# An attention's row maxima: which queue brings them, when, and in which order the sets run

## What was changed

The three parts of a set's maxima are no longer sent by GpSimd in six DMAs after the whole split. SyncE sends each part in one DMA, for both halves of the partitions, as soon as GpSimd has made it. The maxima of set 0 are issued by SyncE ahead of the second chunk's loads in A2, and in A3 between the loads of the first two sets and those of the other six; those of the later sets follow the loads. ScalarE copies the maxima of set 0 before it waits for the stores of the queries and keys. The sets of A2 run as three short, four long, one short.

```diff
--- before.py
+++ after.py
@@ -92,7 +92,10 @@
         self.qwidth = min(nq, CH)
         self.kpb = CH // self.qwidth
         self.otiles = self.qwidth // P
-        self.sets = [(unit, qc) for qc in range(nq // self.qwidth) for unit in range(units)]
+        self.sets = [(unit, 0) for unit in range(units)]
+        if causal:
+
+            self.sets[-1:-1] = [(unit, 1) for unit in range(units)]
 
 
         self.blocks = []
@@ -141,7 +144,7 @@
 
         parts = 2 * NCH
         return {"p1": parts, "rest": parts, "parts": parts, "neg": len(A2.sets), "mturn": len(A2.sets),
-                "msplit": len(A2.sets), "mcopy": len(A2.sets), "pad": 1}.get(what, NT) if self.name == "a3" else 0
+                "msplit": 3 * len(A2.sets), "mcopy": len(A2.sets), "pad": 1}.get(what, NT) if self.name == "a3" else 0
 
     def pieces_by(self, k):
 
@@ -411,7 +414,7 @@
         def loaded(a, i):
 
             if a.causal:
-                return [("a2_ld0", 64)] if i == 0 else [("a2_ld1", 64)] if i < a.units else [("a2_ld2", 64)]
+                return [("a2_ld0" if i == 0 else f"a2_ld{1 + a.sets[i][1]}", 64)]
             return [("a3_ld0", 64)] if i == 0 else [("a3_ld1", 64)] if i == 1 else [("a3_ld2", 128)]
 
         def stores_done(engine, a, chunk=None):
@@ -462,6 +465,8 @@
                         load(0, 0, DUOS, c, tok(c), "a2_ld0")
                         load(0, DUOS, a.duos, c, tok(c), "a2_ld1")
                     else:
+
+                        maxima_transfers(sp, a, 0)
                         load(0, 0, a.duos, c, tok(c), "a2_ld2")
             else:
                 for unit in range(ROPE_UNITS):
@@ -469,32 +474,38 @@
                 stores_done(sp, a)
                 for m in range(a.maps):
                     load(m, 0, DUOS, 0, slice(0, SEQ), f"a3_ld{m}")
+                maxima_transfers(sp, a, 0)
                 for m in range(a.maps):
                     load(m, DUOS, HEADS // HALVES, 0, slice(0, SEQ), "a3_ld2")
 
-        def maxima_transfers(pool, a):
-            for i, (unit, qc) in enumerate(a.sets):
-
+        def maxima_transfers(sp, a, i):
+
+
+            unit, qc = a.sets[i]
+            at = a.duo(unit, 0)
+            for p in range(3):
+                sp.wait_ge(s("att_msplit"), a.after("msplit") + 3 * i + p + 1)
+                r = a.max_row + p
+                sp.dma_start(q_stack(a, qc)[r:r + HALF + 1:HALF, at:at + DUOS, :].rearrange("h n (q t) -> h (n q) t", t=P),
+                             mpart[0:a.mrows, i % 2, p, :]
+                             ).then_inc(s(f"{a.name}_mld{i % 2}"), 16)
+
+        def split_maxima(pool, a):
+            for i in range(len(a.sets)):
                 pool.wait_ge(s("att_mcopy"), a.after("mcopy") + i + 1)
                 if i >= 2:
-                    pool.wait_ge(s(f"{a.name}_mld{i % 2}"), 16 * 6 * (i // 2))
+                    pool.wait_ge(s(f"{a.name}_mld{i % 2}"), 16 * 3 * (i // 2))
                 src, part, left = mturned[0:a.mrows], mpart[0:a.mrows, i % 2], mrest[0:a.mrows]
-                steps = 3 * (a.after("msplit") + i)
-                pool.tensor_copy(part[:, 0, :], src).then_inc(s("max_step"), 1)
-                pool.wait_ge(s("max_step"), steps + 1)
-                pool.tensor_tensor(left, src, part[:, 0, :], ALU.subtract).then_inc(s("max_step"), 1)
-                pool.wait_ge(s("max_step"), steps + 2)
-                pool.tensor_copy(part[:, 1, :], left).then_inc(s("max_step"), 1)
-                pool.wait_ge(s("max_step"), steps + 3)
+                made, lefts = a.after("msplit") + 3 * i, a.after("mcopy") + i
+                pool.tensor_copy(part[:, 0, :], src).then_inc(s("att_msplit"), 1)
+                pool.wait_ge(s("att_msplit"), made + 1)
+                pool.tensor_tensor(left, src, part[:, 0, :], ALU.subtract).then_inc(s("max_left"), 1)
+                pool.wait_ge(s("max_left"), lefts + 1)
+                pool.tensor_copy(part[:, 1, :], left).then_inc(s("att_msplit"), 1)
+                pool.wait_ge(s("att_msplit"), made + 2)
                 pool.tensor_tensor(part[:, 2, :], left, part[:, 1, :], ALU.subtract).then_inc(s("att_msplit"), 1)
-                pool.wait_ge(s("att_msplit"), a.after("msplit") + i + 1)
-                at = a.duo(unit, 0)
-                for half in range(HALVES):
-                    rows = slice(half * DUOS * a.otiles, (half + 1) * DUOS * a.otiles)
-                    for p in range(3):
-                        r = HALF * half + a.max_row + p
-                        pool.dma_start(q_stack(a, qc)[r:r + 1, at:at + DUOS, :].rearrange("r n (q t) -> r (n q) t", t=P),
-                                       mpart[rows, i % 2, p, :]).then_inc(s(f"{a.name}_mld{i % 2}"), 16)
+                if i + 1 < len(a.sets):
+                    pool.wait_ge(s("att_msplit"), made + 3)
 
         @block.sync
         def _(sp):
@@ -544,6 +555,8 @@
             sp.dma_start(arr(9)[0:E, 0:SEQ], gates1.rearrange("e t k -> e (t k)")).then_inc(s("ld_gater"), 16)
 
             attention_transfers(sp, A2, qd2, kd2)
+            for i in range(1, len(A2.sets)):
+                maxima_transfers(sp, A2, i)
 
 
             sp.wait_ge(s("a2_pv"), len(A2.blocks))
@@ -558,6 +571,8 @@
             sp.wait_ge(s("g_used"), NCH * 2 * E)
             sp.dma_start(own_place("rope"), rope_own_in).then_inc(s("ld_rope"), 16)
             attention_transfers(sp, A3, qd3, kd3)
+            for i in range(1, len(A3.sets)):
+                maxima_transfers(sp, A3, i)
 
             sp.wait_ge(s("own_done"), 1)
             sp.dma_start(out.rearrange("(t p) d -> p t d", p=P), x_own[:, 0:OT, :]).then_inc(s("st_out"), 16)
@@ -637,7 +652,7 @@
                 b, duo = divmod(k, DUOS)
                 i, unit, qc, kt, f = a.blocks[b]
                 if duo == 0 and b in a.starts:
-                    pe.wait_ge(s(f"{n}_mld{i % 2}"), 16 * 6 * (i // 2 + 1))
+                    pe.wait_ge(s(f"{n}_mld{i % 2}"), 16 * 3 * (i // 2 + 1))
                 use = ("score", k)
                 buffer_free(use)
                 diag = a.causal and kt >= TPC * qc
@@ -1048,11 +1063,11 @@
             def copy_max(i):
                 act.wait_ge(s("att_mturn"), a.after("mturn") + i + 1)
                 if i:
-                    act.wait_ge(s("att_msplit"), a.after("msplit") + i)
+                    act.wait_ge(s("att_msplit"), a.after("msplit") + 3 * i)
                 act.activation(mturned[0:a.mrows], ps[0:a.mrows, TURN_BANK, 0:P], ACT.Copy).then_inc(s("att_mcopy"), 1)
 
+            copy_max(0)
             stores_done(act, a)
-            copy_max(0)
             for k in range(len(a.rows_beside)):
                 if k < a.nsteps:
                     f = a.blocks[k // DUOS][-1]
@@ -1733,7 +1748,7 @@
             for c in range(NCH):
                 rsqrt(var_made(LN["in0"], NCH) + c, slice(TPC * c, TPC * (c + 1)))
             rsqrts("a1", "y1", "b1", "a2")
-            maxima_transfers(pool, A2)
+            split_maxima(pool, A2)
             rsqrts("b2")
 
             rsqrts("a3")
@@ -1744,7 +1759,7 @@
                 for i, op in enumerate((ALU.subtract, ALU.add)):
                     pool.tensor_tensor(rotated(2 * n + i), arr(n % 2)[:, 2 * i * CH:2 * i * CH + rope_width(n)],
                                        arr(n % 2)[:, (2 * i + 1) * CH:(2 * i + 1) * CH + rope_width(n)], op).then_inc(s("roped"), 1)
-            maxima_transfers(pool, A3)
+            split_maxima(pool, A3)
             rsqrt(var_made(len(LN), 0), slice(0, OT + 1))
```

## The program it belongs to

```python
# block 2: causal attention with ALiBi, 16 heads of 8, 1024 tokens
q, k, v = (to_heads(t) for t in jnp.split(jnp.einsum('ble,fe->blf', x, w_in), 3, axis=-1))
scores = jnp.einsum('bhqd,bhkd->bhqk', q, k) * scale + alibi_bias(H, L)[None]
ctx = jnp.einsum('bhqk,bhkd->bhqd', jax.nn.softmax(scores, axis=-1), v)
...
# block 3: differential attention, two softmax maps, 16 heads of 2 x 8, rotary q and k, not causal
attn1 = jnp.einsum('bhid,bhjd->bhij', q1, k1) * scale
attn2 = jnp.einsum('bhid,bhjd->bhij', q2, k2) * scale
probs = jax.nn.softmax(attn1, axis=-1) - lam * jax.nn.softmax(attn2, axis=-1)
out = jnp.einsum('bhij,bhjd->bhid', probs, v)
```

## Baseline

| what | value |
|---|---|
| time, median of 3 runs | 663.43 us (659.47 to 665.59) |
| the profiled execution's own time | 657.08 us |
| its span, slowest core (core 4) | 655.3 us |
| spans of the 8 cores | 644.2 to 655.3 us |
| busy on that core: TensorE, VectorE, ScalarE, GpSimd | 477.7, 387.2, 242.3, 107.7 us |
| sets of A2, first exponentials' scores to the end | about 224 to 361 us |
| sets of A3 | about 533 to 637 us |
| GpSimd's DMA issues of maxima (L496) | 96, busy 49.7 us |
| chain that ended last: `DMA qs<-mpart`, `POOL qs L496` | 4% and 4% of the span |

### Its profile

How to read it: one execution, slowest core, us unless ns; L and a number is a source line. 1 busy time by engine, 2 the same in 40 slices (tenths; PEclk the granted TensorE clock), 3 DMA queues, 4 the chain that set the end, 5 groups by cost and what they waited for, 6 DMA issues and landing times.

```text
span 655.3 us, 8720 instructions; the slowest of 8 cores (644.2 to 655.3 us)
## 1 busy us (share of the span) xinstructions
PE 477.7 (73%) x3380; PEld 224.3 (34%) x3380; DVE 387.2 (59%) x785; ACT 242.3 (37%) x362; POOL 107.7 (16%) x196
## 2 busy tenths in 40 slices
PE   2923756759662289898879699999746549989774
PEld 2411423347231144433323454444323212323222
DVE  4898464644553278877720455555595648989303
ACT  3510332220030045566666222222134016777652
POOL 1022111110100134220220100000031202524300
PEclk9956578768975579999987879999976557999777
DMA  8400003906038600000000625000017930000000
GB/s 218 112 1 0 1 0 59 277 2 107 26 114 179 93 2 5 3 1 3 2 3 1 199 54 180 0 1 0 17 39 235 159 49 2 3 1 2 3 2 8
DMA packets 26192, 35.39 MB, mean 54 GB/s; under 512 B 5134, under 2 KB 19158, under 8 KB 25870
## 3 DMA queue, kind: packets, MB, share of 16 engines
q1 hardware_dynamic: 23078, 34.67, 22.3%
q0 software_dynamic: 3072, 0.16, 0.3%
HBM read 27.39 MB, written 7.27 MB: 53 GB/s over the span
## 4 chain that ended last, share of the span: by engine, by line
PE 42%; DVE 21%; issue 10%; DMA 9%; POOL 8%; ACT 7%; SPq 2%; POOLq 0%; ACTq 0%; DVEq 0%
PE ps L666 6%; DVE mcol L1241 5%; PE ps L903 4%; PE ps L912 4%; PE ps L914 4%; PE ps L648 4%; DMA qs<-mpart 4%; POOL qs L496 4%; ACT work L1063 4%; PE ps L623 2%; DVE stats L1302 2%; DMA kd<-work 2%; DVE xn L1313 2%; DMA work<-gates 1%; PE ps L786 1%
## 5 line engine op out<-in xcount | busy, mean ns | idle before, releaser
L1241 DVE TENSOR_REDUCE mcol<-ps 128x2 f32<-128x1024 f32 (+3 forms) x160 | 163.5, 1061 | 63.5 <-PE ps L607 34.9
L1063 ACT ACTIVATE work<-ps 128x1024 f32<-128x1024 f32 (+3 forms) x160 | 142.0, 897 | 117.1 <-PE ps L648 65.9
L666 PE MATMUL ps<-work 128*32 128x256 f32 (+2 forms) x1216 | 96.9, 395 | 2.2 <-ACT xn L1045 1.7
L648 PE MATMUL ps<-qs,ks 51*128 51x256 bf16 (+2 forms) x448 | 63.3, 329 | 40.6 <-DMA qs<-mpart 32.4
L623 PE MATMUL ps<-ks,qs 48*128 48x512 bf16 (+4 forms) x320 | 63.0, 399 | 17.8 <-DVE mcol L1241 7.3
L1715 POOL TENSOR_TENSOR rstd<-var,mhalf 128x4 f32<-128x4 f32 (+1 forms) x21 | 21.7, 1034 | 277.7 <-DVE var L1308 231.3
L648 PEld LDWEIGHTS ps<-qs,ks 51*128 51x128 bf16 (+1 forms) x448 | 17.0, 96 | 103.8 <-issue 48.6
L496 POOL DMA_DIRECT2D qs<-mpart x96 | 49.7, 525 | 4.7 <-POOL mpart L489 4.7
L706 PE MATMUL ps<-ident,xn 128*128 128x128 f32 x72 | 19.8, 433 | 29.8 <-DVE xn L1313 29.0
L1581 DVE TENSOR_TENSOR work<-work,ps 128x512 f32<-128x512 f32 x32 | 21.9, 686 | 32.6 <-PE ps L914 29.4
L1185 ACT ACTIVATE work<-ps 128x512 f32<-128x512 f32 x32 | 18.9, 597 | 59.1 <-PE ps L912 59.0
(11 more groups left out here) (257 smaller groups left out, 642.9 us busy)
## 6 DMA issues: line engine op xcount, KB each, us to landing
work<-gates SPq DMA_DIRECT2D x22, 256.0 KB, 6.5
work<-in_vpad SPq DMA_DIRECT2D x2, 2048.0 KB, 14.8
w<-in_w SPq DMA_DIRECT2D x1, 3072.0 KB, 23.9
kd<-work SPq DMA_DIRECT2D x6, 384.0 KB, 3.1
ks<-kd SPq DMA_DIRECT2D x4, 576.0 KB, 15.2
kd<-work SPq DMA_DIRECT2D x6, 256.0 KB, 3.4
work<-in_wmod SPq DMA_DIRECT2D x1, 1152.0 KB
work<-in_rope SPq DMA_DIRECT2D x1, 1024.0 KB, 6.2
```

What stands on the lines that cost most here:

```text
L648: last = pe.matmul(ps[:, 2 * a.buffer[use] + half, j * a.qwidth + f:(j + 1) * a.qwidth], ks[rows, at, (kt + j) * P:(kt + j + 1) * P], q_st ...
L666: last = pe.matmul(ps[row:row + STRIP, AV_BANK, lo:hi], v[:, unit // a.maps, kt + j, sl], pslots[:, k % PSLOTS, sl % HALVES, j * a.qwidth ...
L1063: act.activation(pslots[:, k % PSLOTS, :, f:CH], ps[:, buffer:buffer + 2, f:CH], ACT.Exp).then_inc(s(n + "_exp"), 1)
L1241: dve.tensor_reduce(columns[:, i % 2, :, duo, qt % a.otiles, pc], ps[:, buffer:buffer + 2, 0:keys], AX.X, ALU.max).then_inc(s(n + "_mx"), 1)
```

## Timing with the edit

Faster: a run takes 3.3% less time than it did.

The changed kernel takes 638.81 us (median; 638.56 to 641.31), the kernel before 662.18 us in the same comparison (659.47 to 665.59). The ratio is 0.9666, 95% interval 0.9619 to 0.9714: 23.4 us or 3.3% faster. Executions in which the cores of one die ran at a lower clock than those of the other are left out of all times, which leaves one of four with the old order of the sets; that kernel's trace and the one with six DMAs are of such executions, so from them the stages of cores 0 to 3 alone are read.

The account below looks back on a forecast made before the run. Where the change acts, TensorE's fixed sequence was taken to stand still at a set's first step until its maxima land. Savings of 10 + 4 + 7.5 + 1 + 1 = 23.5 us of 663.4 gave 640 us, range 632 to 650.

Parts of the forecast that it names:

- the start of A2: First step of A2: with the three DMAs ahead of the second chunk's loads it runs near 214, 10 us saved.
- the later sets of A3: Six waits for maxima in A3, 9.2 us: earlier landing covers all but the longest, VectorE keeps perhaps 1; 7.5 us saved.
- the start of A3: First step of A3 starts near 527, not 532.82, but delayed large loads hold the third set's pieces: 1 of 6 us.
- The later sets of A2: Four more waits for maxima in A2, 4.8 us together: one issue after the last part saves 4 us.
- the order of the sets: Sets of A2: the order moves no work; a short set alone at the end may be worth 1 us.
- The forecast's rival: Delayed loads in A2 and A3 stall TensorE, clock down, and SyncE's small DMAs land slower than GpSimd's: 670 us; slower 0.02.

## Afterwards

### Why the prediction was right, and which of its terms were off

The forecast was 640 us (632 to 650) and the time is 638.8. The main cause of the 23.4 us is the shorter wait for the row maxima at the start of the sets, in two parts of about the same size: 11.2 us at the first set of A2, the causal attention, nearly all by the place of three small DMAs ahead of the large loads in SyncE's queue, and about 12 us net in all later stages, most of it in A3, the differential attention, by the shorter way from the split of the maxima to their landing and by the clock that TensorE then keeps. The mechanism was right in its main parts; that the total came within 1.2 us is partly luck, because errors of its terms cancelled: 1.2 and 3.4 us too little at the start of A2 and in the later sets of A3, 2.5 and 2.1 too much at the start of A3 and in the rest of A2. Stage times are medians of eight cores unless others are named.

**The start of A2: 10 us forecast, 11.2 measured (25.0 to 13.8 us from the first maxima to the first step).** The reason was right. With only these DMAs put back behind the loads the stretch was 24.2 us and the kernel took 648.4 us, 9.6 more than the changed one. The step ran 9 us after the last small issue there and 1.1 us after it in the changed kernel. Before, the maxima went through GpSimd's own queue and were late all the same: on core 4 their median from issue to landing was 8.9 us there, against 1.9 us in the quiet stretch of A2's later sets. The Trainium skill has a rule that would make another queue no way around, in "DMA: Bandwidth & Descriptors", section "Queues, rings and completion order": the semaphore increment of a DMA is a strongly ordered write that lands only after every earlier write of that DMA engine, across its queues. By that rule the trace agrees, with 8.9 against 1.9 us; no run here separates it from plain sharing of the 16 DMA engines.

**The start of A3: 1 us gained forecast, 1.5 us lost measured (34.5 to 36.0 us up to the copy of the second set's maxima).** The chain of the forecast was right (first step earlier, large loads later, most of the gain lost at the third set's pieces), its balance was not. The first step came 5.1 us earlier (22.6 to 17.5 us from the first maxima), but the loads of the last six sets, now issued behind the small DMAs, landed so late that the third set's pieces waited 7.4 to 9.9 us and began 34.0 us after the first maxima, where they had begun at 31.9: the whole gain was gone and 2.1 us more. The second set's maxima, queued on TensorE behind the first of these pieces, were turned later with them. Two readings of the forecast failed here, on core 4: it put the piece of the kernel before at 543.17 us, which is VectorE's maxima of it, while the piece ran on TensorE at 542.06; and it let the group of loads land nearer 20 us after its first issue, where TensorE went on with them after 21.7 (509.83 to 531.55 us). With the small DMAs put behind the loads in A3 alone the stretch was 33.9 us, 2.1 shorter, and the kernel's 640.8 us can't be told from 638.8.

**The later sets of A3: 7.5 us forecast, 10.9 measured (stages of 71.6 and 18.5 us to 64.6 and 14.6).** This term was mis-sized, and the step that failed is that it counted the waits alone. The waits were 9.2 us, and the forecast left 1 us for VectorE and some for the last wait. All of them vanished, and TensorE's clock stayed up: in the last stretch of core 4 the granted clock was 0.82 before, a mixture of the two levels of 1.2 and 2.4 GHz, and 1.00 after, the higher one throughout, and 4.8 us were saved where the wait had been 3.1. The Trainium skill's page "TensorE: Matmul & The Clock Gate" has only these two levels too, in Part 1, the clock gate; the trace agrees, with the same eight products at 0.64 us in some places and at 1.08 in others.

**The later sets of A2 and the order of the sets: 5 us forecast, 2.9 measured (135.1 to 132.2 us).** The four waits, 4.8 us, are gone. With the old order alone put back the stage took 130.9 us on cores 0 to 3, against 132.2 there in the changed kernel, and its single time, 637.0 us, is no longer than the changed kernel's 638.8. So the 1 us that the forecast gave to the order does not show; the cores scatter by more than that.

**Why the landing is earlier at each set.** The forecast named GpSimd's six issues, 3.16 us after the split, and that one issue would follow the last part. The number of issues counts most, then the sender and the early start. With three DMAs by SyncE, sent only after the whole split, the kernel took 642.3 us, 3.5 more than with each part sent as it is made. The waits for maxima at the later sets of A3 were at most 0.5 us each then, the last set of A2 waited 0.8 us, and the start of A3 was 1.4 us longer, because the large loads are issued behind these DMAs. With the same three sent by GpSimd at all sets but the first it took 646.7 us. Most of these 4.4 us are at the last set of A3 (3.2 us), whose step on core 4 ran 2.5 us after the last issue ended instead of 1.1. With six DMAs after the split by SyncE it took 673.3 us, more than the kernel before: six issues took 3.65 us, TensorE waited 1.4 us at the middle sets, and its clock fell in some of them, where a set then took 13.2 us instead of 11.8. The forecast's rival had SyncE's small DMAs slower to land than GpSimd's. That is not so: without large loads ahead of them, TensorE went on 1.1 to 1.2 us after SyncE's last issue at nearly every set where it waited (about 2 us at one set, where its wait was 0.4 us or less), and 1.0 to 3.1 us after GpSimd's. For the first byte of a DMA the Trainium skill gives about 600 ns by the hardware path and about 1 us by GpSimd's ("DMA: Bandwidth & Descriptors", "Latency and other measured facts"). The trace agrees in sign only: with three DMAs per set the difference was 0.1 us at the last set of A2 and 1.4 at the last of A3, both from the end of the last issue on core 4.

**Left open.** Why the last of GpSimd's DMAs of a set lands late at some sets and not at others is not known. Why six issues by SyncE made the steps of A2 about 8 us longer than six by GpSimd in the kernel before (142.8 against 134.6 us on cores 0 to 3) was not taken apart; the order of the sets differed too. A kernel that loads the third and fourth set's keys of A3 ahead of the maxima, which might keep the earlier start, wasn't tried, and neither was the changed kernel without ScalarE's earlier copy.

### What to carry to other kernels

Put a small transfer that an engine waits for ahead of large ones in the queue only if what the large ones bring has slack: here the same move was worth 10.4 us where it had, and cost 2.1 us where it hadn't. On a chain that repeats (copy, split, send, land), count the issues after the last product and merge them into few DMAs; going from six by GpSimd after the split to three by SyncE, each part sent as it is made, took the waits of ten sets away. When a wait of TensorE is priced, look at what its clock loses behind it too: a wait of 3.1 us cost 4.8, while one of 0.4 us cost 0.4.

### What the runs showed of the hardware that was not expected

- Three small DMAs, issued in 1.6 us, were seen by TensorE 1.06 us after the last issue ended when SyncE sent them at the last set of A3, and 2.49 us when GpSimd did. At the last set of A2 it was 1.13 and 1.19 us. Of GpSimd's three the last alone was late at the end of A3: the first two landed after 1.12 and 1.05 us there, the third after 2.44 (core 4).
- SyncE's issue took 0.50 us for a DMA that covers both halves of the partitions; for one that covers one half it took 0.57 us in A3 and 0.63 in A2, so six of the smaller ones cost SyncE more than twice as long as three of the larger (3.65 against 1.59 us in A3).
- With a wait of 1.38 us in each set of about 11.8 us, TensorE's granted clock was 1.00 from 573 to 585 us and 0.87 from 585 to 598 us (core 0).
